# Two graph attention layers: guard sums of group 1 at step 20 of group 0, and the sums for other queries at other steps

**Trace summary.** The page is one execution under the profiler, slowest core; times in us unless marked ns, Lnnn a source line. Parts: engine busy times, 40 slices in busy tenths (PEclk is TensorE's granted clock), DMA queues, the critical chain, the costliest instruction groups (busy, mean ns, idle before and its releaser), DMA issues.

```text
span 355.6 us, 5623 instructions; the slowest of 8 cores (349.5 to 355.6 us)
## 1 busy us (share of the span) xinstructions
PE 306.1 (86%) x1929; PEld 88.5 (25%) x1929; DVE 282.4 (79%) x562; ACT 222.3 (63%) x435; POOL 140.8 (40%) x202
## 2 busy tenths in 40 slices
PE   3251379899899999999999999999999998998990
PEld 2010112222222322222222222222222222422340
DVE  2682258489988699979979997998999989879815
ACT  0020165569577777777867787786779866776730
POOL 8860000021424742845384284608425741634001
PEclk9995558999999999999999999999999999999997
DMA  7999999999999996699299769930000000000000
GB/s 161 157 160 172 171 169 178 174 191 171 173 174 167 166 182 128 112 173 194 50 166 161 153 100 177 182 77 3 1 0 3 0 2 0 2 1 1 2 0 15
DMA packets 6490, 37.95 MB, mean 107 GB/s; under 512 B 746, under 2 KB 1150, under 8 KB 2238
## 3 DMA queue, kind: packets, MB, share of 16 engines
q0 software_dynamic: 4608, 33.56, 55.2%
q1 hardware_dynamic: 1854, 4.04, 5.1%
HBM read 71.01 MB, written 0.14 MB: 200 GB/s over the span
## 4 chain that ended last, share of the span: by engine, by line
PE 46%; DVE 23%; DMA 14%; issue 10%; ACT 3%; POOL 2%; POOLq 0%; another core or an unknown queue 0%; ACTq 0%; DVEq 0%
PE acc L1339 22%; DVE score L932 15%; DMA edges<-in_adj_dram 10%; PE sums L1352 9%; PE score L1318 7%; DMA x<-in_nodes_dram 4%; PE sums L1290 3%; ACT probs L588 2%; PE acc L1309 1%; DVE logs L871 1%; DVE logs L864 1%; PE acc L1290 1%; PE acc L1373 1%; DVE u_wide L906 1%; DVE u_whole L898 1%
## 5 line engine op out<-in xcount | busy, mean ns | idle before, releaser
L932 DVE SCALAR_TENSOR_TENSOR score<-s_row,nd_col,edges 128x512 f32<-128x512 f32 x288 | 221.4, 805 | 29.7 <-ACT probs L588 25.4
L588 ACT ACTIVATE probs<-score,d_col 128x512 f32<-128x512 f32 x288 | 183.5, 690 | 66.7 <-PE score L1318 66.5
L1339 PE MATMUL acc<-probs,values 128*64 128x512 f32 x576 | 143.4, 617 | 0.0
L1352 PE MATMUL sums<-probs,den_ones 128*9 128x512 f32 x576 | 69.3, 594 | 0.0
L1318 PE MATMUL score<-u_rows,ones_b 32*128 32x512 bf16 x288 | 55.1, 393 | 10.4 <-DVE score L932 8.0
L1339 PEld LDWEIGHTS acc<-probs,values 128*64 128x64 f32 x576 | 35.6, 138 | 59.9 <-issue 47.7
L390 POOL DMA_DIRECT2D edges<-in_adj_dram x32 | 17.9, 575 | 76.3 <-DVE score L932 75.5
L1318 PEld LDWEIGHTS score<-u_rows,ones_b 32*128 32x128 bf16 x288 | 13.3, 91 | 90.1 <-DVE score L932 60.5
L1290 PE MATMUL sums<-edges,guard_weights 128*8 128x512 bf16 x192 | 13.6, 398 | 13.0 <-DMA edges<-in_adj_dram 12.5
L463 POOL TENSOR_TENSOR stats<-stats,half_neg 128x4 f32<-128x4 f32 x7 | 9.4, 1349 | 31.5 <-DVE stats L1153 31.5
L647 ACT COPY sums_sb<-sums 128x512 f32<-128x512 f32 x11 | 6.5, 592 | 24.2 <-PE sums L1290 21.4
(11 more groups left out here) (209 smaller groups left out, 274.6 us busy)
## 6 DMA issues: line engine op xcount, KB each, us to landing
edges<-in_adj_dram POOLq DMA_DIRECT2D x32, 1024.0 KB, 27.6
s_row<-far_rows_dram SPq DMA_DIRECT2D x5, 256.0 KB, 5.8
values<-in_entities_dram SPq DMA_DIRECT2D x1, 1024.0 KB, 8.4
x<-in_nodes_dram SPq DMA_DIRECT2D x1, 640.0 KB, 18.1
nodes_T_sb<-in_nodes_T_dram SPq DMA_DIRECT2D x3, 128.0 KB, 13.3
x<-in_nodes_dram SPq DMA_DIRECT2D x1, 256.0 KB, 14.0
x<-in_nodes_dram SPq DMA_DIRECT2D x1, 128.0 KB, 21.3
out_dram<-values SPq DMA_DIRECT2D x1, 128.0 KB, 1.7
```

Of the source, the lines that this page charges most:

```text
L588: nc.scalar.activation(probs[:, k % PROBS, :], score[k % BANKS][:, :], ACT.Exp, bias=d_col[:, layer_of(n), jt:jt + 1], scale=BIG).then_inc ...
L932: dve.scalar_tensor_tensor(out=score[k % BANKS][:, :], in0=s_row[:, n % 2, :], scalar=nd8_col[:, layer_of(n), jt:jt + 1], in1=edges[:, edg ...
L1339: ins = pe.matmul(acc[m % 2][h:h + HALF, :], values[layer_of(n)][:, jt, :], probs[:, k % PROBS, :], start=k < first_step(m) + 2, stop=k >= ...
L1352: last = pe.matmul(sums[q * QUAD:q * QUAD + WINDOWS + 1, :], den_ones[:, :], probs[:, (b * QUADS + q) % PROBS, :], start=b * QUADS == firs ...
```

**Timings so far.**

- time, median of 3 runs: 354.91 us (354.41 to 355.33)
- the profiled execution, its own time: 357.35 us
- its span, on core 1, the slowest: 355.6 us
- spans of the 8 cores: 349.5 to 355.6 us
- granted TensorE clock of the cores: 0.949 to 0.990
- PE busy: 306.1 us (86%)
- DVE busy: 282.4 us (79%)
- ACT busy: 222.3 us (63%)

**Computes.**

```python
# layer 0, Wh = x @ W, We = entities @ W
scores = (Wh @ a1)[:, None] + (We @ a2)[None, :]
e = where(scores > 0, scores, 0.2 * scores)
e = where(adj > 0, e, NEG_BIG)
x = layernorm(x + elu(softmax(e, axis=1) @ entities + x))
# layer 1, Wh = x @ W.T
e = leaky_relu((Wh @ a1)[:, None] + (Wh @ a2)[None, :], 0.2)
x = layernorm(x + elu(softmax(where(adj > 0, e, NEG_INF), axis=1) @ Wh))
```

**Change tried.** In group 0 the guard sums of group 1 go from step 16 to 20, their copy and turn from 20 to 24. The `guard` chain of group 1 goes from two parts a step from step 24 on to three parts a step from 27 on. The 13 parts of `other_queries` go from steps 9, 12, 15 of group 0 to 16, 18, 20, and in group 1 from 10, 12, 13, 14, 16, 17, 18, 20, 21, 22 to 6 to 14 and 19. The work itself is the same.

```diff
     GUARD_SUMS_AT, KEEP_SUMS_AT, TURN_GUARD_AT = 16, 20, 20
+    SECOND_SUMS_AT, KEEP_SECOND_AT, TURN_SECOND_AT, SECOND_GUARD_AT = 20, 24, 24, 27
     GUARD_AT = (17, 24)
...
-    OTHERS_AT = (9, 12, 15, T + 10, T + 12, T + 13, T + 14, T + 16, T + 17, T + 18, T + 20, T + 21, T + 22)
+    OTHERS_AT = (16, 18, 20) + tuple(range(T + 6, T + 15)) + (T + 19,)
...
-                if n in LATE and jt == KEEP_SUMS_AT:
+                if n in LATE and jt == (KEEP_SUMS_AT if n > 0 else KEEP_SECOND_AT):
                     keep_sums(guard=n + 1)
...
-                if n < G and jt >= due(GUARD_AT, n):
+                if n == 0 and jt >= SECOND_GUARD_AT:
+                    for _ in range(3):
+                        next(guards, None)
+                if 0 < n < G and jt >= due(GUARD_AT, n):
                     next(guards, None)
                     if n in LATE:

                         next(guards, None)
...
-                if n in LATE and jt == GUARD_SUMS_AT:
+                if n in LATE and jt == (GUARD_SUMS_AT if n > 0 else SECOND_SUMS_AT):
                     guard_sums(n + 1)
-                if n in LATE and jt == TURN_GUARD_AT:
+                if n in LATE and jt == (TURN_GUARD_AT if n > 0 else TURN_SECOND_AT):
                     turn_sums(guard_copy(n + 1))
```

**After the run.** The kernel now needs 0.9% more time.

The kernel after took 358.01 us (median of 4 runs, 357.56 to 358.94), the kernel before 355.01 us (354.41 to 355.33) beside it. The ratio is 1.009 with a 95% interval of 1.0064 to 1.0115: slower by 3 us. The profiled execution has its slowest core, core 2, at a span of 356.5 us; the eight cores span 352.7 to 356.5 us (before 349.5 to 355.6). So here the quickest core is 3.2 us longer and the slowest only 0.9, as the profiled execution of before was a long one (357.35 us). Averaged over the eight cores and all executions the span is 354.3 us, and 351.5 us before.

A forecast was written before the change was run, and what follows sets the result against it. It took in-order TensorE, nearly always busy in groups 0 and 1, as the bound. Group 0 gains 1.5 us, a lag of 3 or 4 us follows, 1.5 us is regained: net plus 1.9 us, 356.8 us, range 353.6 to 359.0.

The forecast's parts named there:

- the landing: Group 1, rest of x: there at about 84.8 us, step 6 ends at 82.3 us, so VectorE waits at least 2.5 us.
- the gain of group 0: Group 0: later guard sums and first products for other queries spare TensorE waits, some 1.5 us gained together.
- the chain behind them: End of group 0: the shorter guard chain costs a little, as the query row must wait for VectorE's 0.29 us reduction.
- the density: Group 1: eight more small steps behind consecutive scores, about 1.3 us each against TensorE's 1.1, grow the lag to 3 or 4 us.
- the lag at TensorE's next fill: Group 1, step 7: TensorE's fill comes at about 86.3 us, where it took place at 84.7 us before; 1.6 us.
- the recovery: Later in group 1: TensorE has some 1.5 us of idle time from which to regain lost time.
- The other side: Group 1: x earlier or enough tiles in hand hides the wait, group 0 keeps 1.5 us: 353.4 us; chance of faster 0.2.

**Why the prediction was right in its direction, and where it missed.**

**The cause.** The kernel is 3.0 us slower (358.01 for 355.01 us) because VectorE's first use of the last 20 tiles of x moved from step 10 of group 1 to step 6, ahead of their landing. With nothing changed in the old kernel but that one product, four steps earlier, the time was 357.83 us beside 355.1 us (ratio 1.0093, interval 1.0057 to 1.013), the same loss as the whole change's 1.009. With the later sums for other queries put back in the changed kernel it was 355.27 us. The prediction named this as the loss, and it held: the landing did not move (17.9 us after its issue, 18.1 us before), and VectorE waited up to 3.2 us for it. A core that waits has its end fixed by the landing: in the changed kernel the first score of group 2 starts 28.5 us after the product on five of the six cores that wait over 1 us (29.6 us on the sixth), and from there each core takes 245.0 us to the end.

**How a wait of VectorE becomes time.** VectorE had finished the score of step 6 and stood 2.90 us on the slowest core, with the score of the next step behind the product. That score's bank had been free since 79.77 us, when the exponential of step 2 ended, but it started at 83.58 us. The Trainium skill ("TensorE: Matmul & The Clock Gate", section "Architectural detail: the array is 16× 32×32, not 1× 128×128") states that VectorE's queue is strictly first in, first out. The trace agrees: nothing overtook the waiting product in 2.90 us. From 84 to 94 us VectorE is busy 9.96 of 10 us on that core, so it doesn't recover its lead over TensorE.

**Missed: the gain of group 0.** The prediction took 1.5 us of gain from the later guard sums and called the chain behind them cheap, a wait for one 0.29 us reduction. With the guard part alone the time was 355.21 us beside 355.3 us (ratio 0.9999), no gain. The wait for the last edge chunk did go, as forecast: from 0.67 to 2.47 us to at most 0.24 us on every core of that kernel (in the whole change the slowest core alone still waited 1.12 us). But VectorE reached the chain while the turn still stood behind eight matmuls in TensorE's program, and stopped for 3.17 us on every core. Before, the stop had been 0.9 us on five cores and over 2 us on three. TensorE then ran out of scores for 0.83 us, and on six of eight cores fell to its lower clock: 16 sums took up to 3.6 us where they take 1.9 us. The term was read from the turn forward; the wait was at its other end. In the changed kernel with the chain begun two steps later, and the later sums at their old steps, VectorE stood 0.98 us and no core's clock fell there. From step 16 of group 0 to step 4 of group 1 the cores then took 20.8 us on average, where they took 22.4 us before and 22.9 us with the guard part alone. So a gain of 1.5 us was there to be had, but not with this chain. Even then the time was 354.98 us, as before: with the product at its old step seven cores now waited for the landing of x, up to 2.3 us, and on three the clock fell in group 1.

**Missed: the density.** The prediction took the lag at TensorE's next fill, 1.6 us, and let it grow to 3 or 4 us because eight small steps follow each other. On the slowest core it came to 3.2 us, but for another reason: VectorE's whole wait of 2.9 us came through, and only 0.3 us more. With the ten later steps made as dense but begun at step 10, after the landing, the time was 354.53 us beside 355.1 us (ratio 0.9992), no cost. With the one product moved, the time from step 4 of group 1 to group 2 grew by just the wait (1.1 to 3.0 us for waits of 1.2 to 3.1 us) on the five cores that kept a full clock. With all the sums for other queries moved, in the old kernel or the changed one, it grew by the wait and 0.3 us where the clock didn't add to it. So the other moved steps cost 0.3 to 0.4 us, and only behind a wait. The clock can add more: with the one product moved, 1.6 us on the three cores whose granted clock fell to 0.83 or 0.85 late in the group. In the changed kernel it added 1.1 us on one core and nothing on two others, the slowest among them, though there too the clock fell behind the wait (eight matmuls in 3.49 us for 1.94).

**Missed: the recovery.** The prediction gave back 1.5 us from TensorE's idle time later in group 1. None came back: in the changed kernel a wait of 1.2 us cost 1.5 us by the start of group 2, one of 3.2 us cost 3.5 us. The engine without slack there is VectorE, before the change as well: from 84 to 94 us it was busy 9.8 to 9.9 of 10 us on every core, where TensorE was busy 9.1 us on seven of the eight. TensorE's 1.5 us of idle time were themselves waits for VectorE's scores, and couldn't be won back from VectorE; on the six cores that waited over 1 us they grew to 2.0 to 2.5 us. Core 0 of before and core 2 of after, from 84 to 94 us (busy us and instructions of PE, PEld, DVE, ACT, POOL; then the clock, the DMA share and GB/s):

```profile
84.00:94.00 10.00, 9.08 (x68) 2.60 (x68) 9.93 (x21) 5.71 (x10) 3.56 (x4) 1.00 1.01 170
84.00:94.00 10.00, 9.59 (x47) 2.60 (x47) 9.96 (x23) 5.33 (x9) 1.54 (x1) 0.83 1.03 175
```

**The sum.** The forecast of 1.9 us lies in what is left of a lag of 3 to 4 us when 1.5 us are regained. The 1.5 us of group 0 can't be in it as well, and needn't be, since a core that waits for the landing keeps nothing of what it saved ahead of it. So the missing gain didn't change the forecast time. Counting 1.6 us where the whole wait of VectorE counts was too little, the growth by dense steps was too much, and that the two made up a lag of the right size is luck. The recovery had nothing to offset it: it is why 1.9 us was forecast where 3.0 us was measured, inside the range of 353.6 to 359.0 us.

**The other side.** The way to a faster kernel was that the cores had enough tiles in hand to hide the wait. Two of the eight cores did hide it (0.2 us of wait), but only since they came into group 1 late, at 77.2 and 76.9 us (the median of before was 75.1 us), and their x was there early, at 79.9 and 79.6 us. A third came as late, at 77.1 us, had its x at 81.0 us and waited 1.4 us. An early core waits and a late core has lost its time already, so all eight come to group 2 after 107.6 us, where the median of before was 105.8 us.

**What to carry to other kernels.**

Before an instruction is moved forward in an in-order engine, put the landing of its data (issue plus time to landing, from the profile of before) beside the time of the step it moves to. Here the landing took 17.4 to 19.5 us from its issue on every core of every kernel profiled, wherever its first use stood, and one instruction ahead of it held all work behind it. Where two engines meet, place both ends: a chain moved on VectorE should begin when the other engine's program, not its own, has come to what it waits for. And where a landing is the floor, time saved ahead of it is spent again at it. A loss is regained only on the engine that has slack: ask which engine is full behind the wait.

**What was not expected of the hardware.**

- TensorE's clock fell to its lower level behind gaps that were each short. With the guard part alone, the gaps ahead of the fall were 0.47 and 0.83 us, and the 16 sums behind them took 3.42 us for 1.90. The Trainium skill ("TensorE: Matmul & The Clock Gate", section "What's actually happening") has two clocks of the array, 1.2 and 2.4 GHz, set by how busy it has lately been. The trace agrees on the two levels: 1.90 and 3.42 us for the same matmuls, the second nearly all at half speed. The gaps alone don't decide it: behind the same two gaps, two other cores of the same execution kept the full clock (1.91 us). Of the 24 cores profiled in the three kernels with the 3.17 us stop, 15 fell; of the 8 with the stop cut to 0.98 us, none.
- The stretch of group 1 is the same to 0.02 us on all eight cores before the change (30.73 to 30.75 us), with spans that differ by 6 us. So none of that spread comes from this stretch, and a stretch of one kernel can be held against that of another core by core, more sharply than the times can: 30.73 and 30.63 us here belong to two orders of the same work.
- A wait of 1.15 us on VectorE (with the one product moved) left TensorE without a score only 13 us later, at 93.48 us, where a gap of 0.93 us that stood there before had grown to 1.44 us. The row that loses the time and the row that shows it can be far apart.
